# Graph layer and mixture of experts: counts and gate products moved within TensorE's order

### What is the reference?

```python
def gnn(x):                                 # x: 1250 x 512, normalized
    alpha, beta = x @ wc, x @ wn
    sums = segment_sum(beta[dst], src)
    counts = segment_sum(ones, src)
    return alpha + sums / counts[:, None] + bias

def ffn(x):                                 # x normalized again
    probs = softmax(x @ Wr + br)            # 8 experts
    G, idx = max(probs), argmax(probs)
    h1 = relu(einsum('nh,ehf->nef', x, W1) + b1)
    eo = einsum('nef,efh->neh', h1, W2) + b2
    return G[:, None] * eo[idx]

x = x + gnn(layernorm(x)); x = x + ffn(layernorm(x))
```

### Which lines change?

The wait for all rounds of the last block moves from ahead of the branch to `sums(1)`, and `sums(0)` waits for the first round of that block only. The counts of blocks 2 and 3 move from the head of `sums(2)` into `sums(1)`, ahead of `router(0)`. The gates' products move from behind `up(3)` to ahead of it and of the wait for the second set of expert numbers. The other branch of the program gets the old wait.

```diff
             partial(8)
             pe.wait_ge(s("bank_out"), NT * QB)
-            pe.wait_ge(s("turned_out"), ROUNDS * NT)
...
                 h_turn(2)
+                gate_slots()
                 pe.wait_ge(s("experts_ready"), 2)
                 up(3, 1)
-                gate_slots()
                 xs_turn(4)
...
                 def sums(i):
 
+                    if i == 1:
+                        pe.wait_ge(s("turned_out"), ROUNDS * NT)
                     if i >= 2:
                         pe.wait_ge(s("x1_ready"), i - 1)
                     if i >= 3:
                         rank(i - 3).then_inc(s("ranked"), 1)
-                    if i % 2 == 0:
+                    if i == 0:
+
+                        pe.wait_ge(s("turned_out"), ROUNDS * (NT - 1) + 1)
+                        two_counts(0)
+                    elif i % 2 == 0 and i > 2:
                         two_counts(i)
                     pe.wait_ge(s("lhs_ready"), i + 2)
...
                             second_turn(i - 1)
+                    if i == 1:
+                        two_counts(2)
                     if i >= 1:
                         router(i - 1)
...
             with pe.Else():
+                pe.wait_ge(s("turned_out"), ROUNDS * NT)
```

### What does the profiler show before the change?

One profiled execution on the slowest core, in us unless ns is written; L12 is line 12 of the kernel. 1 busy time (PEld: TensorE's weight loads), 2 busy tenths in 40 slices (PEclk: granted clock), 3 DMA queues, 4 the chain that ended last, 5 costly groups with the idle time before them and its releaser, 6 DMA issues.

```text
span 306.9 us, 7562 instructions
## 1 busy us (share of the span) xinstructions
PE 295.3 (96%) x2107; PEld 165.6 (54%) x2108; DVE 223.7 (73%) x843; ACT 194.6 (63%) x543; POOL 59.1 (19%) x61
## 2 busy tenths in 40 slices
PE   7999999999999999999999999999999999999992
PEld 3555765666657756667777777443353333333320
DVE  3999999999899999316564577747857444677680
ACT  2888797977977978865434453649635455555540
POOL 1030000000000000095000000300438773333312
PEclk9999999999999999999999999999999999999998
DMA  6960059900000000009504304791244553111211
GB/s 207 348 214 1 2 175 383 387 13 0 0 0 0 0 0 1 2 19 388 212 36 129 114 34 138 215 364 42 74 134 138 170 167 92 50 67 58 60 37 31
DMA packets 16446, 34.53 MB, mean 113 GB/s; under 512 B 1575, under 2 KB 2379, under 8 KB 16415
## 3 DMA queue, kind: packets, MB, share of 16 engines
q1 hardware_dynamic: 11694, 21.77, 20.5%
q0 software_dynamic: 3136, 9.56, 10.0%
q10 hardware_dynamic: 1584, 2.84, 2.6%
HBM read 28.96 MB, written 5.78 MB: 113 GB/s over the span
## 4 chain that ended last, share of the span: by engine, by line
PE 76%; DVE 8%; issue 2%; DMA 1%; ACT 1%; POOL 0%; POOLq 0%; DVEq 0%; ACTq 0%
PE bankA L1574 15%; PE bankA L1511 9%; PE bankB L1536 8%; PE bankA L1722 8%; PE bankC L1555 8%; PE bankB L1722 7%; PE bankB L1712 4%; PE bankA L1712 3%; DVE ring L944 3%; PE bankC L1778 2%; PE bankT L1700 2%; PE bankT L1601 2%; PE bankR L1494 2%; PE bankR L1609 1%; DMA mid<-node_rows,node_i 1%
## 5 line engine op out<-in xcount | busy, mean ns | idle before, releaser
L944 DVE TENSOR_SCALAR ring<-tabs,lists 128x280 bf16<-128x280 f16 x330 | 79.5, 286 | 1.1
L633 ACT ACTIVATE ring<-tabs,lane_half 128x128 bf16<-128x128 f16 x208 | 65.8, 395 | 0.1
L1574 PE MATMUL bankA<-beta,lhs 128*128 128x512 f32 x200 | 54.0, 409 | 0.0
L1511 PE MATMUL bankA<-ring 128*128 128x280 bf16 (+27 forms) x603 | 46.3, 228 | 0.4 <-DVE ring L944 0.3
L1511 PEld LDWEIGHTS bankA<-ring 128*128 128x128 bf16 x603 | 40.2, 97 | 3.6 <-DVE ring L944 1.0
L1574 PEld LDWEIGHTS bankA<-beta,lhs 128*128 128x128 f32 x200 | 35.4, 189 | 6.6 <-issue 0.2
L1536 PE MATMUL bankB<-w_graph,xT 128*128 128x512 f32 x80 | 37.0, 605 | 0.0
L1555 PE MATMUL bankC<-w_graph,xT 128*128 128x512 f32 x80 | 36.5, 599 | 0.0
L541 POOL TENSOR_TENSOR w2x<-w2x,bias_b 128x512 f32 x10 | 11.9, 1186 | 111.9 <-DVE w2x L920 111.6
L784 ACT COPY w2x<-w_sb 128x2048 f32 x11 | 20.9, 1904 | 17.3 <-PE bankB L1724 7.1
L942 DVE TENSOR_SCALAR ring<-tabs,lane_half 128x128 bf16<-128x128 f16 x122 | 30.2, 247 | 0.4 <-ACT lane_half L655 0.2
(11 more groups left out here) (279 smaller groups left out, 550.9 us busy)
## 6 DMA issues: line engine op xcount, KB each, us to landing
w_sb<-in_L_ffn_W SPq DMA_DIRECT2D x8, 1024.0 KB, 9.8
w2x<-in_L_ffn_W SPq DMA_DIRECT2D x8, 1024.0 KB, 11.9
node_rows<-w2x ACTq DMA_DIRECT2D x10, 257.0 KB, 3.2
w2x<-in_x SPq DMA_DIRECT2D x9, 256.0 KB, 8.6
w_graph<-in_L_gnn_wn SPq DMA_DIRECT2D x4, 256.0 KB, 5.0
w_graph<-in_L_gnn_wc SPq DMA_DIRECT2D x1, 1024.0 KB, 8.1
tabs<-tables POOLq DMA_DIRECT2D x1, 380.0 KB, 6.1
bias_b<-in_L_gnn_bias POOLq DMA_DIRECT2D x1, 256.0 KB, 4.4
```

The lines of the kernel that those rows point to most:

```text
L633: last = nc.scalar.activation(ring[:, r, 0:P], iota16[:, 0:P], ACT.Sign, scale=-1.0, bias=lane_half[:, bass.ds(i * TPC + r, 1)])
L944: last = V.tensor_scalar(ring[:, r, P:OH], iota16[:, :], key[:, bass.ds(i * TPC + r, 1)], 1.0 if r in on_act else 2.0, ALU.is_equal, ALU.mult)
L1511: last = mm(bankA[q][:, col:col + n], ring[:, r, 0:P], ring[:, r, P + k0:P + k0 + n], start=start, stop=True, skip_group_check=True)
L1574: last = mm(bankA[par][:, :], lhs[:, par, d, :], beta[:, a, d, :], start=(d, a) == first, stop=True, skip_group_check=True)
```

### What were the times without the change?

| | us |
|---|---|
| median of 3 runs | 309.29 (309.29 to 309.77) |
| the profiled execution's own time | 308.78 |
| its span in the profile | 306.9 |
| TensorE matmul busy | 295.3 (96%) |
| VectorE busy | 223.7 (73%) |
| ScalarE busy | 194.6 (63%) |
| GpSimd busy | 59.1 (19%) |
| mean granted TensorE clock | 0.996 |

### Did it help?

The kernel needs nearly the same time, 0.2% less.

| | before | after |
|---|---|---|
| median of 20 runs each, us | 309.23 | 308.56 |
| span in the profile, us | 306.9 | 306.8 |
| TensorE matmul busy, us | 295.3 | 296.0 |

The ratio is 0.998, with a 95% interval of 0.9973 to 0.9987: the kernel is faster by 0.67 us. The forecast was 1.4 us; 308.56 lies in the stated range of 307.4 to 308.9, but the gain is about half of the forecast. Busy time says nothing here; the positions of single rows do. TensorE's lines shown here have numbers lower by one in the kernel after (L1842 is now L1841).

A forecast was written before the change was run, and what follows sets the result against it. The prediction took TensorE, busy almost without a break, to set the end, so filling three of its gaps gains 0.5 + 0.6 + 0.3 = 1.4 us: 309.29 - 1.4 = 307.9 us, range 307.4 to 308.9.

The forecast's parts named there:

- First counts, ahead of all block sums: First gap: TensorE stands 0.55 us before the first counts while its sequencer reads the flag and branches; claimed gain 0.5.
- The second norm's output, feared as a bound: Bound on the first gap: first second norm ends at 142.41, may not move; first transpose at 143.11, so up to 0.7 fits.
- Counts ahead of the first router products: Second gap: router products wait 0.68 us for ScalarE's copy of xT; 20 count products fill it; claimed gain 0.6.
- Gates' products ahead of up(3): Third gap: TensorE waits 0.43 us for xT before up(3); gates' products fill it; 0.4, counted as 0.3.
- a gap of 0.4: Before up(3): up(3) starts near 224.5 instead of 223.92, but the same 1.0 us is gone behind it: 0.4.
- Behind each place the work is paced by TensorE, so the gains should reach the end.: After all three places, gathers and weight loads included: the whole 1.4 us was to reach the end.
- The prediction's strongest way to the other side: Flag read stays exposed, bare experts read loses 0.7 at third place, gather swallows the rest: 310.0 us; slower given 0.04.
- the third place: Before up(3): claimed gain 0.3; in the adverse case a loss of 0.7 from about 1.1 us of bare experts read.
- the reading of the flag exposed: Part of the adverse case, before the first counts: the flag read stays uncovered, against a claimed gain of 0.5.
- a gather that swallows the gains of the counts: Part of the adverse case: the gather before up(0) swallows the rest of the gains; no separate size given.

### Why was the prediction right in its direction and wrong in its size?

The change moved work of TensorE at three places. The forecast was 0.5 + 0.6 + 0.3 = 1.4 us; measured were 0.67 us (309.23 to 308.56, ratio 0.998, 0.9973 to 0.9987). The main cause of the measured outcome: the two moves of counts give about 1.2 us, and the move of the gates' products takes about 0.5 back, because it makes VectorE late with a weight copy that TensorE then waits for. With the gates' products put back behind up(3) the kernel took 307.55 us against 308.76 before; with their move alone it took 309.27. With the whole change and that copy made earlier it took 307.4. (Up(3) and down(3) are the first and the second products of token tile 3, down(2) the second of tile 2, and xs_turn(3) the transposes ahead of up(3).)

- First counts, ahead of all block sums, forecast 0.5. Right in kind, and 0.2 too small. TensorE had stood 0.55 us behind the wait for the last third while its sequencer read the flag. After the change the read starts at 135.2 instead of 136.2, under the last partial products, and the counts follow those at once. The gain in place is 0.72 us (0.78 less a head start of 0.06): the gap, and 0.16 of the counts that now overlap the product ahead of them. The second norm's output, feared as a bound because it might not move, moved along and ended at 141.22.
- Counts ahead of the first router products, forecast 0.6. Right: 0.58 us (1.36 - 0.78). TensorE's wait for xT fell from 0.68 to 0.20. At xs_turn(3), 77 us later, 1.30 us of both gains was still there, gathers and weight loads included.
- Gates' products ahead of up(3), forecast 0.3. Wrong in sign. The forecast took a gap of 0.4 as filled and allowed 0.1 us for the reading of up(3)'s expert number behind 50 small products. The reading took more: the read began at 222.9, while the products ran from 222.12 to 223.26, and up(3) started 0.48 us after them. At down(2) the place had cost 0.07 us (1.30 - 1.23). With the read put ahead of xs_turn(3) the 0.48 vanished. The Trainium skill, "Advanced Engine Details and Errata", section "Sequencer and Instruction Queues", gives TensorE a queue of 64 instructions, which it calls complicated with tiling, and lets a control instruction start when the sequencer comes to read it. The 50 products are 100 instructions with their weight loads, so an estimate from that depth is a read that can start once 36 of them are gone, 0.4 us into their 1.14. The read began at 222.9, 0.8 us into them: that it does not start with the first of them agrees, and the depth itself no run here shows.
- "Behind each place the work is paced by TensorE, so the gains should reach the end." This step failed, and cost most. What follows up(3) is not one order of TensorE but two: TensorE's, in which gates' products ahead of or behind up(3) weigh the same, and VectorE's, which begins with up(3)'s output and runs over the gates, two results, a bias gather and the landing of a store to the weight copy that down(3) needs. Before the change that copy ended at 236.99 and down(3) started at 237.24. After it, down(3) started at 236.50, 0.14 us behind the end of the copy (235.12, 1.24 long in the chain), so an estimate of the slack before is only 0.1 us (237.24 - 236.99 - 0.14). The gates' move alone agrees: the copy came 0.75 later and down(3) 0.65. Products ahead of up(3) delay VectorE's order by what they and the read take beyond the wait that they fill (1.1 us with the move alone: up(3) at 225.01 against 223.92); products behind up(3) had run beside VectorE's own copy of its output. After the change TensorE came to down(3) 1.23 us earlier and the copy was done only 0.64 earlier. Down(3) stood idle for 0.32 and lost 0.55 in all: its first product was 0.74 us ahead, and from the next on 0.69. With the whole change and the copy moved ahead of the result that waits for the store, the kernel took 307.4 us, and TensorE was still 1.30 ahead at down(3) and at the end.
- The store of result 0 took 2.89 us from issue to landing and stands on VectorE's order. The Trainium skill, "DMA: Bandwidth & Descriptors", section "Anatomy of one DMA — SWDGE (gpsimd) path", puts the fixed part of such a transfer at about 2.0 us and adds the bytes at 436 per ns. For a whole tile of 128 x 512 f32 (262 KB) that is an estimate of 2.6 us; the measured landing is a little longer, and the measurement decides. The landing does follow TensorE: with the gates' products put back behind up(3), up(3) and the issue of this store both came 1.35 us sooner than before the change (222.57 against 223.92, 230.48 against 231.83), and the result that waits for it 1.38.
- The prediction's strongest way to the other side had the bare read of the expert number turn the third place into a loss, with 1.1 us. The mechanism was there, with 0.48; the other parts of it (the reading of the flag exposed, a gather that swallows the gains of the counts) did not come.
- That 308.56 lies in the stated range is not the merit of its mechanism: the range was wide enough for a loss that the forecast did not count, and the counts gave 1.3 us where 1.1 was counted.

Not tried: each move of counts alone (their shares are read from one trace), and the sooner read together with the sooner copy.

### What carries over to other kernels?

A gap on the busiest engine may be filled only with work whose delay of the next output nobody else feels. Ask of each product that moves ahead of another: which engine starts on that other's output, and how much slack has its order until the busiest engine needs it back? And a register read placed behind 50 small products stood bare here; put it where the engine waits anyway.

### What did the runs show of the hardware?

Reading one number for TensorE's sequencer took 0.30 us for the load and 0.15 and 0.02 for the operations behind it. From the start of the load to the first product passed 0.8 us in the kernel after (222.9 to 223.75) and 0.9 with the gates' move alone (224.1 to 225.01). Reading the flag ahead of the branch took 0.49 + 0.17 + 0.03 us.

A short wait of TensorE costs more than the idle time that the profile shows, as products in a row overlap. In the timeline they start 0.43 us apart, with 0.59 us each. Around the wait of down(3) the starts lie 0.92 us apart (235.58 to 236.50), and the next 0.48 (to 236.98): 0.54 us lost, where 0.32 us of idle time stands. With the gates' move alone it was 0.67 lost (236.84, 237.89, 238.37) where 0.45 stands.
